# Graph attention on 16 heads: complement masks for four of sixteen block rows, ANDs on pairs, and an operand read as upper halves

**Profiler page.** One profiled execution on the slowest core, in us unless ns is written; L12 is line 12 of the kernel. 1 busy time (PEld: TensorE's weight loads), 2 busy tenths in 40 slices (PEclk: granted clock), 3 DMA queues, 4 the chain that ended last, 5 costly groups with the idle time before them and its releaser, 6 DMA issues.

```text
span 1136.8 us, 40960 instructions
## 1 busy us (share of the span) xinstructions
PE 1030.8 (91%) x18522; PEld 864.1 (76%) x18522; DVE 738.9 (65%) x1280; ACT 701.0 (62%) x771; POOL 73.5 (6%) x78
## 2 busy tenths in 40 slices
PE   1998789999999999999996893899999999999997
PEld 1665789999999999999993563677678678678764
DVE  6997699888888888988866997433233333333322
ACT  4785899999999998999835673323223223223221
POOL 4000000000000000000003221001010001001000
PEclk9999899999999999999997995899999999999999
DMA  7662535353534343435234855982801001044000
GB/s 222 234 234 95 224 114 187 114 188 114 183 107 164 114 155 116 182 115 187 77 123 158 304 172 145 368 364 96 315 21 38 20 20 39 20 172 182 20 11 19
DMA packets 41398, 162.94 MB, mean 143 GB/s; under 512 B 6784, under 2 KB 6784, under 8 KB 32896
## 3 DMA queue, kind: packets, MB, share of 16 engines
q1 hardware_dynamic: 38048, 150.41, 37.1%
q0 software_dynamic: 3184, 10.02, 3.0%
HBM read 117.53 MB, written 42.88 MB: 141 GB/s over the span
## 4 chain that ended last, share of the span: by engine, by line
PE 73%; DVE 8%; issue 6%; DMA 5%; ACT 3%; POOL 0%; SPq 0%; DVEq 0%; POOLq 0%; ACTq 0%
PE psum L1243 15%; PE psum L1356 15%; PE psum L1368 15%; PE psum L1244 11%; PE psum L1256 10%; PE psum L1303 3%; ACT gm L692 3%; DMA wsp<-wall 2%; DMA wall<-wsp 1%; PE psum L1309 1%; PE psum L1224 1%; DMA xg<-x_dram,from_now 1%; PE psum L1336 1%; DVE wall L948 1%; PE psum L1296 1%
## 5 line engine op out<-in xcount | busy, mean ns | idle before, releaser
L692 ACT ACTIVATE gm<-s1row,steep_bias 128x2048 int8<-128x2048 f32 x208 | 397.1, 1989 | 22.8 <-PE psum L1244 17.5
L1243 PE MATMUL psum<-bda,gm 128*128 128x99 bf16 x4096 | 318.0, 209 | 14.8 <-issue 11.8
L1244 PE MATMUL psum<-bdt,gm 128*128 128x66 f16 x4096 | 317.4, 194 | 9.6 <-issue 9.6
L1243 PEld LDWEIGHTS psum<-bda,gm 128*128 128x128 fp8e4 x4096 | 313.5, 98 | 16.2 <-issue 12.9
L1244 PEld LDWEIGHTS psum<-bdt,gm 128*128 128x128 fp8e4 x4096 | 313.1, 98 | 11.0 <-issue 11.0
L1356 PEld LDWEIGHTS psum<-xgT,wall 128*128 128x128 f16 x3648 | 206.5, 98 | 7.8 <-POOLq L605 2.4
L1356 PE MATMUL psum<-xgT,wall 128*128 128x128 f16 x3648 | 208.1, 220 | 3.1 <-POOLq L605 1.9
L764 ACT ACTIVATE hid<-psum,b_all 128x128 f32<-128x128 f32 x304 | 87.0, 368 | 191.6 <-PE psum L1356 191.6
L1368 PE MATMUL psum<-wall,hidT 128*128 128x512 f16 x912 | 202.9, 379 | 0.0
L926 DVE TENSOR_TENSOR gm<-gm,adj 128x512 int32<-128x512 int32 x256 | 173.2, 686 | 15.4 <-ACT gm L692 13.6
L1368 PEld LDWEIGHTS psum<-wall,hidT 128*128 128x128 f16 x912 | 87.8, 98 | 98.8
(11 more groups left out here) (208 smaller groups left out, 1005.5 us busy)
## 6 DMA issues: line engine op xcount, KB each, us to landing
stage<-in_L_ffn_w_dram SPq DMA_DIRECT2D x32, 1024.0 KB, 6.9
wall<-wsp SPq DMA_DIRECT2D x16, 2048.0 KB, 12.6
wsp<-pre_hl SPq DMA_DIRECT2D x48, 512.0 KB, 4.2
adj_in<-in_adj_dram SPq DMA_DIRECT2D x16, 1024.0 KB, 5.0
s1row<-s_dram SPq DMA_DIRECT2D x16, 1024.0 KB, 5.1
wsp<-wall SPq DMA_DIRECT2D x16, 512.0 KB, 16.3
x_in<-in_x_dram SPq DMA_DIRECT2D x16, 256.0 KB, 2.7
px<-in_x_dram SPq DMA_DIRECT2D x16, 256.0 KB, 3.1
```

The lines of the kernel that those rows point to most:

```text
L692: act.activation(gm[j][:, :], s1row[h % 2][:, :], ACT.Relu, bias=steep_bias[:, j, h:h + 1], scale=STEEP).then_inc(step_ready, 1)
L1243: pe.matmul(sums[:, it, 0:WB], gm[j][:, it * P:(it + 1) * P].bitcast(fp8), src_a[:, j, :], start=False, stop=(j == NT - 1), skip_group_che ...
L1244: ins = pe.matmul(sums[:, it, WB:WB + WD], gm[j][:, it * P:(it + 1) * P].bitcast(fp8), src_t[:, j, :], start=False, stop=(j == NT - 1), sk ...
```

**Starting point.**

| what | value |
|---|---|
| median of 3 runs | 1135.12 us (1135.04 to 1137.74) |
| the profiled execution's own time | 1138.5 us |
| its span | 1136.8 us |
| mean granted TensorE clock | 0.969 of full speed |
| TensorE matmul busy | 1030.8 us, 91% of the span |
| VectorE busy | 738.9 us, 65% |
| ScalarE busy | 701.0 us, 62% |

**Computes.**

```python
# N = 2048 tokens, H = 16 heads, DH = 32, adj: 2048 x 2048 of 0 and 1
seq = (x @ W_seq).reshape(N, H, DH)
score1 = einsum('nhd,d->hn', seq, a1);  score2 = einsum('nhd,d->hn', seq, a2)
scores = leaky_relu(score1[:, :, None] + score2[:, None, :], 0.2)
scores = scores + (1 - adj) * -65500
attn = softmax(scores, -1)
hidden = einsum('hij,jhd->ihd', attn, seq).reshape(N, 512)
x = x + elu(hidden @ W_out + b_out)        # x was layer-normed on the way in
x = x + mixture_of_experts(layernorm(x))   # 4 experts, one chosen per token; not touched by the change
```

**Modification.** Four block rows (4, 5, 10, 11) are left out of the adjacency matmuls. For them VectorE makes, after the AND, a second mask by XOR of the masked bytes with the adjacency (tile `others`), and line 1244's matmul for these rows takes that mask in place of the first. The ANDs (and XORs) run on two neighbouring block rows at a time. The steep operand is kept in fp32; TensorE reads only the upper 16 bits of each element as bf16 (a stride of two), which leaves six preparation steps for a head where there were eight. VectorE builds 3 block rows of the step in even heads and 4 in odd ones. The four groups' sums are all read after the second pair, not one by one after block rows 2 to 5.

```diff
-    BD_STEPS = 8
+    BD_STEPS = 6
-    ON_DVE = (4, 9, 14)
+    ON_DVE = ((4, 9, 13), (4, 7, 10, 13))
+    OTHERS = (4, 5, 10, 11)
+    BY_SUM = tuple(j for j in range(NT) if j not in OTHERS)
...
-        bda = [sb(f"bda{b}", [P, NT, QB, C], bf16) for b in range(2)]
+        bda = [sb(f"bda{b}", [P, NT, QB, C], fp32) for b in range(2)]
+        bda_top = [t[:, :, :, :].bitcast(bf16).rearrange("p t q (c k) -> p t q c k", k=2)[:, :, :, :, 1] for t in bda]
...
                 if k == 0:
-                    dve.tensor_tensor(bw1[:, :, :], v, fac_b[...].to_broadcast([P, NT, C]), ALU.mult)
+                    dve.tensor_tensor(bda[b][:, :, 0, :], v, fac_b[...].to_broadcast([P, NT, C]), ALU.mult)
...
+                elif k == 3:
+                    dve.tensor_tensor(bda[b][:, :, 1, :], bda[b][:, :, 0, :], bda_top[b][:, :, 0, :], ALU.subtract)
...
+                    dve.tensor_tensor(bda_top[b][:, :, 2, :], bda[b][:, :, 1, :], bda_top[b][:, :, 1, :], ALU.subtract)
...
+                for jp in range(NT // 2):
+                    for j in (2 * jp, 2 * jp + 1):
+                        if j in PRE_AT and PRE_AT.index(j) < len(PRE_OF[h]):
+                            split_lo(PRE_OF[h][PRE_AT.index(j)])
+                        if j in ON_DVE[hh]:
+                            ...
+                            dve.tensor_scalar(gm[j], s1row[hh][:, :], neg_s2[:, j, h:h + 1], SEVEN_BITS, ALU.is_gt, ALU.mult).then_inc(on_dve, 1)
...
+                    at_least(dve, on_dve, made_dve)
+                    dve.wait_ge(step_ready, made_act)
+                    pair, edges = two_rows(gm_all, 2 * jp), two_rows(adj8, 2 * jp)
+                    if 2 * jp in OTHERS:
+                        dve.tensor_tensor(pair, pair, edges, ALU.bitwise_and).then_inc(pair_masked, 1)
+                        dve.wait_ge(pair_masked, len(OTHERS) // 2 * h + OTHERS.index(2 * jp) // 2 + 1)
+                        dve.tensor_tensor(two_rows(others_all, OTHERS.index(2 * jp)), pair, edges, ALU.bitwise_xor).then_inc(g_ready, 2)
                     else:
-                    dve.tensor_tensor(step[:, :], step[:, :], adj8[:, j, :].bitcast(i32), ALU.bitwise_and).then_inc(g_ready, 1)
-                    if not first and 2 <= j < 2 + GROUPS:
-                        read_group(h - 1, j - 2)
+                        dve.tensor_tensor(pair, pair, edges, ALU.bitwise_and).then_inc(g_ready, 2)
+                    if not first and jp == 1:
+                        for g in range(GROUPS):
+                            read_group(h - 1, g)
...
             def masked(j, g, src_a, src_t):
+                small = others[j] if j in OTHERS else gm[j]
...
-                    ins = pe.matmul(sums[:, it, WB:WB + WD], gm[j][:, it * P:(it + 1) * P].bitcast(fp8), src_t[:, j, :], ...)
+                    ins = pe.matmul(sums[:, it, WB:WB + WD], small[:, it * P:(it + 1) * P].bitcast(fp8), src_t[:, j, :], ...)
...
-                src_a = bda[b][:, :, :, :].rearrange("p t q c -> p t (q c)")
+                src_a = bda_top[b].rearrange("p t q c -> p t (q c)")
...
-                        for j in range(NT):
+                        for j in BY_SUM:
                             pe.matmul(sums[:, it, WB:WB + WD], adj8[...].bitcast(fp8), src_t[:, j, :], ...)
```

More of the change, by code:

```diff
@@ L59, in gat_moe_kernel @@
     TAIL_J = 4
-    ON_DVE = (4, 9, 14)
-    STEPS_ACT = NT - len(ON_DVE)
+    ON_DVE = ((4, 9, 13), (4, 7, 10, 13))
+    OTHERS = (4, 5, 10, 11)
+    BY_SUM = tuple(j for j in range(NT) if j not in OTHERS)
+    STEPS_DVE = [sum(len(ON_DVE[g % 2]) for g in range(h)) for h in range(H + 1)]
+    STEPS_ACT = [NT * h - STEPS_DVE[h] for h in range(H + 1)]
     LOGITS_AT = 5
@@ L130, in gat_moe_kernel @@
         adj8 = sb("adj8", [P, NT, N], u8)
-        gm = [sb(f"gm{j}", [P, N], i8) for j in range(NT)]
+        gm_all = sb("gm", [P, NT, N], i8)
+        gm = [gm_all[:, j, :] for j in range(NT)]
         assert at[0] == w0_region + 2 * WHOLE
@@ L134, in gat_moe_kernel @@
         vext_region = w0_region + 4 * WHOLE
-        bda = [sb(f"bda{b}", [P, NT, QB, C], bf16) for b in range(2)]
+        bda = [sb(f"bda{b}", [P, NT, QB, C], fp32) for b in range(2)]
+        bda_top = [t[:, :, :, :].bitcast(bf16).rearrange("p t q (c k) -> p t q c k", k=2)[:, :, :, :, 1] for t in bda]
         bdt = [sb(f"bdt{b}", [P, NT, QD, C], fp16) for b in range(2)]
-        bw1 = sb("bw1", [P, NT, C], fp32)
         bw2 = sb("bw2", [P, NT, C], fp32)
@@ L142, in gat_moe_kernel @@
         s1row = [sb(f"s1row{b}", [P, N], fp32) for b in range(2)]
+        others_all = sb("others", [P, len(OTHERS), N], u8)
+        others = {j: others_all[:, i, :] for i, j in enumerate(OTHERS)}
         pre_hl = [sb(f"pre_hl{b}", [P, 2, F], fp16) for b in range(2)]
@@ L314, in gat_moe_kernel @@
         step_ready, g_ready, g_used = sem("step_ready"), sem("g_ready"), sem("g_used")
+        pair_masked = sem("pair_masked")
         group_done, group_read, on_dve = sem("group_done"), sem("group_read"), sem("on_dve")
@@ L688, in _ @@
                         split_hi(PRE_OF[h][PRE_AT.index(j)])
-                    if j in ON_DVE:
+                    if j in ON_DVE[h % 2]:
                         continue
                     at_least(act, g_used, NT * (h - 1) + j + 1)
-                    act.activation(gm[j][:, :], s1row[h % 2][:, :], ACT.Relu, bias=steep_bias[:, j, h:h + 1], scale=STEEP).then_inc(step_ready, 1)
+                    act.activation(gm[j], s1row[h % 2][:, :], ACT.Relu, bias=steep_bias[:, j, h:h + 1], scale=STEEP).then_inc(step_ready, 1)
             def chunk_hi(c):
@@ L863, in make_bd @@
                 if k == 0:
-                    dve.tensor_tensor(bw1[:, :, :], v, fac_b[:, :, h:h + 1].to_broadcast([P, NT, C]), ALU.mult).then_inc(bd_chain, 1)
+                    dve.tensor_tensor(bda[b][:, :, 0, :], v, fac_b[:, :, h:h + 1].to_broadcast([P, NT, C]), ALU.mult).then_inc(bd_chain, 1)
                 elif k == 1:
@@ L867, in make_bd @@
                 elif k == 2:
-                    dve.wait_ge(bd_chain, done + 1)
-                    dve.tensor_copy(bda[b][:, :, 0, :], bw1[:, :, :]).then_inc(bd_chain, 1)
-                elif k == 3:
                     dve.wait_ge(bd_chain, done + 2)
                     dve.tensor_copy(bdt[b][:, :, 0, :], bw2[:, :, :]).then_inc(bd_chain, 1)
+                elif k == 3:
+                    dve.tensor_tensor(bda[b][:, :, 1, :], bda[b][:, :, 0, :], bda_top[b][:, :, 0, :], ALU.subtract).then_inc(bd_chain, 1)
                 elif k == 4:
                     dve.wait_ge(bd_chain, done + 3)
-                    dve.tensor_tensor(bw1[:, :, :], bw1[:, :, :], bda[b][:, :, 0, :], ALU.subtract).then_inc(bd_chain, 1)
-                elif k == 5:
+                    dve.tensor_tensor(bdt[b][:, :, 1, :], bw2[:, :, :], bdt[b][:, :, 0, :], ALU.subtract).then_inc(bd_chain, 1)
+                else:
                     dve.wait_ge(bd_chain, done + 4)
[L878 to L884, removed]
+                    dve.tensor_tensor(bda_top[b][:, :, 2, :], bda[b][:, :, 1, :], bda_top[b][:, :, 1, :], ALU.subtract).then_inc(bd_chain, 1)
             def read_group(h, g):
@@ L908, in split_lo, with two_rows @@
                 dve.scalar_tensor_tensor(pre_hl[g % 2][:, 1, :], stage[g % 2][:, :], SCALE, pre_hl[g % 2][:, 0, :], ALU.mult, ALU.subtract).then_inc(pre_lo, 1)
+            def two_rows(a, j):
+                return a[:, j:j + 2, :].rearrange("p a n -> p (a n)").bitcast(i32)
             def head(h, first, last):
@@ L912, in head @@
                 dve.wait_ge(s1_loaded[hh], 16 * (h // 2 + 1))
-                made = 0
-                for j in range(NT):
[L915 to L921, removed]
-                    else:
-                        made += 1
-                        dve.wait_ge(step_ready, STEPS_ACT * h + made)
-                    step = gm[j].bitcast(i32)
-                    dve.tensor_tensor(step[:, :], step[:, :], adj8[:, j, :].bitcast(i32), ALU.bitwise_and).then_inc(g_ready, 1)
-                    if not first and 2 <= j < 2 + GROUPS:
-                        read_group(h - 1, j - 2)
[L929 to L932, removed]
@@ new lines, in head @@
+                made_dve, made_act = STEPS_DVE[h], STEPS_ACT[h]
+                for jp in range(NT // 2):
[3 more added lines that the diff above has]
+                        if j in ON_DVE[hh]:
+                            if not first:
+                                dve.wait_ge(g_used, NT * (h - 1) + j + 1)
+                            dve.tensor_scalar(gm[j], s1row[hh][:, :], neg_s2[:, j, h:h + 1], SEVEN_BITS, ALU.is_gt, ALU.mult).then_inc(on_dve, 1)
+                            made_dve += 1
+                        else:
+                            made_act += 1
+                    at_least(dve, on_dve, made_dve)
[5 more added lines that the diff above has]
+                        dve.tensor_tensor(two_rows(others_all, OTHERS.index(2 * jp)), pair, edges, ALU.bitwise_xor).then_inc(g_ready, 2)
+                    else:
```

(17 more changed lines are left out.)

**Predicted.** TensorE was taken to bound the sixteen heads; eight even heads gaining 2 us and eight odd ones 1.1 us sum to 25 us, giving 1110 us, range 1096 to 1129 us.

**Outcome.** The edit saved 1.2% of the run time.

| | before | after |
|---|---|---|
| median, runs interleaved on one chip | 1136.43 us (4 runs) | 1121.74 us (4 runs) |
| ratio after / before | | 0.9881, 95% interval 0.9853 to 0.9908 |
| span of the profiled execution | 1136.8 us | 1120.2 us |
| mean granted TensorE clock | 0.969 | 0.963 |

The kernel is 1.2% faster, 14.7 us, where 25 us were forecast.

The account below looks back on a forecast made before the run.

Parts of the forecast that it names:

- The saving on TensorE: Adjacency stage, 8.16 us for 256 matmuls: a quarter goes, 2.04 us per head, 33 us over sixteen heads.
- VectorE's load: VectorE per head: XORs on pairs add at most 2.7 us, half a step 0.64, some 1.4 comes back; about 1.9 us more.
- the odd heads: Odd heads: about 25 us to VectorE's last AND plus 4 us of TensorE work, so 29 us, a gain of about 1 us.
- The even heads: Even heads: they stay bound by TensorE and gain about 2 us each.
- VectorE's idle time: VectorE before its group reads: some 3 us idle per head, set against about 1.9 us of new work.
- The rival that the prediction priced: TensorE reading steep columns at stride two: if pace halves, 165 us more, about 1275 us; slower by over 0.3% given 0.14.
- The reads of all four groups' sums in one go: Odd heads: VectorE can't go on past the fourth block row until the last group is read; inside the 29 us count.

**Why the prediction was right in direction and too large in size.**

**The main cause of the measured time.** TensorE bounded the sixteen heads before the change: VectorE waited for it for 48.5 us, and it waited for VectorE's masks for 2.9 us. The change takes 2.07 us per head from TensorE, 33 us in all. The XORs that this costs VectorE made VectorE the bound: TensorE now waits 19.5 us for its ANDs, works at half clock behind four of the waits, and less than a third of the saving comes through. With the second masks made in the first head alone, and TensorE's work left as it is, the kernel took 1094.88 us, 27 us less than the changed kernel; with no complement rows and the rest of the change kept it took 1131.41 us. So the four rows gain 36.5 us where VectorE has no XORs to run, and 9.7 us where it has. The 36.5 us are more than 33: TensorE's stops that the profile explains by nothing are 13.5 us from 120 to 575 us in the kernel without complement rows, and 1.1 us in the one with the masks of the first head; why is open.

**The saving on TensorE**, a quarter of the adjacency stage of 8.16 us, was right: the stage takes 6.08 to 6.10 us.

**VectorE's load**, some 1.9 us more per head, was right too: its busy time per two heads rose from 51.07 to 54.64 us on the mean of six stretches, 1.8 us per head.

**The step that failed: the odd heads, counted at 29 us, a gain of about 1 us.** The prediction added them up as about 25 us from the read of the last group to VectorE's last AND, and 4 us of TensorE work behind it. From one last group read to the next the odd heads took 30.25 us on the mean, where the kernel before took 30.07: no gain at all. The even heads, forecast to gain about 2 us, took 26.44 us and gained 2.2. Against the forecast an odd head lost 1.3 us and an even one won 0.2 us; over eight pairs that is 8 x (1.3 - 0.2) = 9 us of the 10 us that are missing. The rows of VectorE show which term was wrong. In two odd heads, head 11 and then head 9 (heads count from 0), these are the read of the last group, the last AND (the first of three in its row; the others are of the next head) and the next read of the last group (start us, us, what):

```profile
440.90 0.57 DVE L893 TENSOR_REDUCE a_sb<-psum 128x132 f32<-128x396 f32 x1 [0.32 <-PE psum L1258]
464.35 3.48 DVE L936 TENSOR_TENSOR gm<-gm,adj 128x1024 int32<-128x1024 int32 x3
470.20 0.56 DVE L893 TENSOR_REDUCE a_sb<-psum 128x132 f32<-128x396 f32 x1
```

```profile
383.78 0.57 DVE L893 TENSOR_REDUCE a_sb<-psum 128x132 f32<-128x396 f32 x1 [0.32 <-PE psum L1258]
407.24 3.48 DVE L936 TENSOR_TENSOR gm<-gm,adj 128x1024 int32<-128x1024 int32 x3
414.55 0.57 DVE L893 TENSOR_REDUCE a_sb<-psum 128x132 f32<-128x396 f32 x1 [0.32 <-PE psum L1258]
```

One AND lasts 1.22 us, so up to the end of the last AND both take 24.7 us; the 25 us were right. Behind it head 11 takes 4.6 us, in which VectorE is at work throughout, and head 9 takes 6.1 us, where 4 us were forecast.

**What differs between the two is TensorE's clock.** In each odd head TensorE waits 2.0 to 2.5 us for VectorE's last two ANDs, in two stops, and behind four of these waits its granted clock fell to half (1.2 of 2.4 GHz) for 3.4 us. The trace shows the one of head 9 in steps of 2 us, with these columns: length; busy us and instructions of TensorE, its weight loads, VectorE, ScalarE, GpSimd; granted clock, DMA share, GB/s.

```profile
404.00:406.00 2.00, 1.22 (x33) 1.08 (x29) 1.91 (x3) 2.00 (x2) 0.00 (x0) 1.00 0.92 336
406.00:408.00 2.00, 0.79 (x16) 0.65 (x16) 2.00 (x4) 2.00 (x2) 0.00 (x0) 1.00 0.39 160
408.00:410.00 2.00, 1.50 (x30) 1.50 (x31) 2.00 (x3) 2.00 (x2) 0.00 (x0) 0.80 0.30 74
410.00:412.00 2.00, 2.00 (x32) 2.00 (x30) 2.00 (x4) 2.00 (x2) 0.00 (x0) 0.50 1.02 422
412.00:414.00 2.00, 2.00 (x49) 2.00 (x47) 1.14 (x4) 0.70 (x2) 0.00 (x0) 0.85 0.10 37
```

At half clock 32 matmuls start in 2 us; at full clock it is 57 (297 to 299 us). VectorE arrives for the group sums at 410.63 us, at the time of the slow matmuls, and waits in turn; its busy time falls to 1.14 of 2 us. The odd heads with such a fall (3, 7, 9 and 13) took 30.6 to 30.8 us, and those without (1, 5 and 11) 29.3 us, close to the 29 us of the forecast. A kernel in which the clock alone differs was not run; the 1.4 us come from heads of one trace. Among heads 3 to 14 the kernel before had one such fall, at 405 to 409 us, behind a stop of 1.9 us. It lies in the odd head of 31.15 us that the prediction read from that trace, the longest of six.

**Why VectorE's idle time did not take this up.** The prediction set 1.9 us of new work against some 3 us of idle time per head. That idle time was VectorE waiting for TensorE, and it shrinks as TensorE gets quicker. Per two heads it was 58.88 - 51.07 = 7.8 us; the saving on TensorE takes 4.1 us of it and the new load 3.6 us, and nothing is left. So every delay lengthens the pair. The two shortest of the six stretches took 55.20 and 55.55 us; the three that begin behind a fall of the clock took 57.00 to 57.12 us; one of 56.72 us has a stop of TensorE of 1.6 us in it that the profile explains by nothing.

**Where the prediction was lucky.** The kernel without complement rows already gained 5.6 us by the medians, from the rest of the change, for which the sum had no gain of its own. The four rows, on which the 25 us were counted, brought 9.7 us on top.

**The rival that the prediction priced, a slower TensorE through the operand's stride of two** (1275 us), did not come at that size. From 300 to 360 us, at full clock, a pair of a 99-column and a 66-column matmul starts every 76.8 ns on the mean, and every 75.6 ns in the kernel before and with the bf16 operand put back. That is 1.5%, an estimate of 0.6 us for the 512 such pairs of two heads. With the bf16 operand put back the kernel took 1126.56 us, 4.8 us more; and 52.7 us per two heads were reached with the strided operand in place. The Trainium skill, "SBUF — State Buffer", section "Door 1: The DMA port swizzle", says that accesses keep full bandwidth when each 16-byte line is hit at least twice, and that each access that crosses to a new line pays a penalty. At a step of 4 bytes a line is hit four times, by an estimate from that size, and the trace agrees in that the pace is kept but for the 1.2 ns.

**The reads of all four groups' sums in one go**, counted as a hindrance to odd heads, show no cost of their own: without complement rows but with these reads the kernel was 0.6% faster than before, and with the second masks made in the first head alone, these reads still in place, the loss is gone. They were not tried apart from the rest.

**What to carry to other kernels.**

Idle time that an engine spends waiting for the bottleneck is no room for new work: recompute it at the period that the change aims at, here 58.88 - 4.1 us per two heads, before load is added. When three engines stand within some 10% of each other, size such a trade by halves: two complement rows took 1117.55 us, four took 1121.74 us. Look too at what the waits do to TensorE's clock: behind waits of 2.5 us it worked at half clock for 3.4 us in four odd heads here. And look for the third: with VectorE relieved, ScalarE, busy throughout, held the two heads at 52.73 us.

**What the runs showed of the hardware that was not expected.**

- An AND over 1024 int32 columns takes 1220 ns, one over 512 took 686 ns; in a row they start every 1.13 us and every 0.60 us. The pairs save about 0.07 us of 1.2.
- The last subtraction of the operand, which now writes every second 16-bit place, takes 799 ns, against 701 ns when it wrote bf16 without gaps, so two casts of 0.43 us fewer are a little less than they look.
- A stop of TensorE of 0.86 us and then one of 1.64 us were followed by 3.4 us at 1.2 GHz in four of the odd heads, and by none in others with the same two stops (180 to 183 us and 463 to 466 us). What decides it is open.
